# Attention in groups of four steps, with a contiguous copy of the queries for the maxima

## The edit

A new buffer (q_for_max) gets the high part of q once more, by a ScalarE copy that reorders its columns so that the 128 queries of a maxima tile lie side by side; the maxima read their weights there. Steps are placed in groups of four: the scores of four steps with the maxima at four places (before the first pass, after five, after ten and after all sixteen), then the values of the same four steps, with the projections after the second and the fourth. The ring of probabilities grows from five slots to six, and the other events move to fit.

```diff
--- before.py
+++ after.py
@@ -52,9 +52,10 @@
 
 
 STEPS = 2 * TPB
-RING = 5
+RING = 6
 CHUNK = HALF // P
 PASSES = 4
+GROUP = 4
 STAGE = STEPS * PAIRS
 QUAD = TPB // 2
 
@@ -70,37 +71,39 @@
         s0 = STEPS * u
         for s in range(STEPS):
             g = s0 + s
-            first = g // 2 * 2
+            first, n = g // GROUP * GROUP, g % GROUP
             for i in range(PASSES):
-                pe.append((first + 0.35 * (g % 2) + 0.08 * i, ("qk", u, s, i)))
-            act.append((first + 0.36 + 0.39 * (g % 2), ("exp", u, s)))
-            pe.append((first + 2 + 1.3 + 0.1 * (g % 2), ("pv", u, s)))
+                pe.append((first + 0.13 * (PASSES * n + i), ("qk", u, s, i)))
+            act.append((first + 0.13 * PASSES * (n + 1) - 0.05, ("exp", u, s)))
+            pe.append((first + 2.5 + 0.3 * n, ("pv", u, s)))
             half, kt = divmod(s, TPB)
             if kt > 1:
                 pool.append((g + 1.5, ("sum", u, half, kt)))
             elif kt == 1:
-                dve.append((g + 0.35, ("sum", u, half)))
+                dve.append((first + 2.5, ("sum", u, half)))
         for n in range(2 * TPB):
-            x = s0 - 10 + n // 2 * 2 + (0.7 if n % 2 else -0.05)
+            x = s0 - TPB + n // GROUP * GROUP + (-0.01, 0.64, 1.29, 2.09)[n % GROUP]
             pe.append((x, ("max", u, n // 2, n % 2)))
-            dve.append((x + 0.15, ("red", u, n // 2, n % 2)))
-        for x, kind, half in ((-16, "k", 0), (-14, "k", 1), (-12, "q", 0), (-8, "q", 1)):
-            pe.append((s0 + x + 0.9, (kind, u, half)))
-            act.append((s0 + x + 1.2, (kind, u, half)))
-            dve.append((s0 + x + 1.5, (kind, u, half)))
-        for x, half in ((-6, 0), (-4, 1)):
-            pe.append((s0 + x + 0.9, ("v", u, half)))
-            act.append((s0 + x + 1.2, ("v", u, half)))
-        for x, half in ((-2, 0), (6, 1)):
-            dve.append((s0 + x - 0.95, ("neg", u, half)))
-            sp.append((s0 + x - 0.9, ("row", u, half)))
+            dve.append((x + 0.1, ("red", u, n // 2, n % 2)))
+        for x, kind, half in ((-13.1, "k", 0), (-12.3, "k", 1), (-9.1, "q", 0), (-5.1, "q", 1)):
+            pe.append((s0 + x, (kind, u, half)))
+            act.append((s0 + x + 0.15, (kind, u, half)))
+            if kind == "q":
+                act.append((s0 + x + 0.25, ("qm", u, half)))
+            dve.append((s0 + x + 0.45, (kind, u, half)))
+        for x, half in ((-8.3, 0), (-4.3, 1)):
+            pe.append((s0 + x, ("v", u, half)))
+            act.append((s0 + x + 0.15, ("v", u, half)))
+        for x, half in ((0, 0), (8, 1)):
+            dve.append((s0 + x - 1.5, ("neg", u, half)))
+            sp.append((s0 + x - 1.4, ("row", u, half)))
         for x, half in ((8, 0), (16, 1)):
-            act.append((s0 + x + 1.55, ("o", u, half)))
-            pe.append((s0 + x + 2 + 1.5, ("den", u, half)))
-            act.append((s0 + x + 2 + 1.8, ("den", u, half)))
-            sp.append((s0 + x + 4.2, ("den", u, half)))
-            dve.append((s0 + x + 5.7, ("rcp", u, half)))
-            sp.append((s0 + x + 5.9, ("inv", u, half)))
+            act.append((s0 + x - 0.45, ("o", u, half)))
+            pe.append((s0 + x + 2.3, ("den", u, half)))
+            act.append((s0 + x + 2.45, ("den", u, half)))
+            sp.append((s0 + x + 2.5, ("den", u, half)))
+            dve.append((s0 + x + 4.25, ("rcp", u, half)))
+            sp.append((s0 + x + 4.3, ("inv", u, half)))
             pool.append((s0 + x + 8.6, ("norm", u, half)))
     for b in range(BATCH):
         before, here, after = STAGE * (b - 1), STAGE * b, STAGE * (b + 1)
@@ -109,26 +112,26 @@
         sp.append((before - STAGE + 30, ("edges", b)))
         for half in range(2):
             (pool if b > 0 else dve).append((before + 0.7 + 8 * half, ("conv", b, half)))
-            dve.append((before + 11.3 + 16 * half, ("stats", b, half)))
-        dve.append((before + 31.3, ("var", b)))
-        act.append((before + 31.8, ("sqrt", b)))
-        dve.append((before + 39.3, ("scale", b)))
+            dve.append((before + 6.9 + 8 * half, ("stats", b, half)))
+        dve.append((before + 22.9, ("var", b)))
+        act.append((before + 23.9, ("sqrt", b)))
+        dve.append((before + 30.9, ("scale", b)))
         for t in range(TPB):
-            act.append((before + 41.45 + 2 * (t // QUAD) + 0.01 * t, ("xn", b, t)))
+            act.append((before + 34.95 + 4 * (t // QUAD) + 0.01 * t, ("xn", b, t)))
         pool.append((before + 48.7, ("bias", b)))
         pool.append((before + 56.7, ("xs", b)))
-        for x, half in ((45.6, 0), (46.9, 1)):
+        for x, half in ((46.9, 0), (47.7, 1)):
             pe.append((before + x, ("xt", b, half)))
-            act.append((before + x + 0.3, ("xt", b, half)))
-        for x, kind, half in ((7.3, "fwd", 0), (13.8, "fwd", 1), (29.8, "both", 1), (43.3, "both", 0)):
+            act.append((before + x + 0.15, ("xt", b, half)))
+        for x, kind, half in ((38.9, "fwd", 0), (42.9, "fwd", 1), (46.9, "both", 1), (54.9, "both", 0)):
             dve.append((here + x, (kind, b, half)))
-        for x, half in ((54.9, 0), (62.9, 1)):
+        for x, half in ((62.9, 0), (63.7, 1)):
             pe.append((here + x, ("tp", b, half)))
-            dve.append((here + x + 0.6, ("tp", b, half)))
-        late = 12 if b == BATCH - 1 else 0
-        for x, half in ((14.9, 0), (22.9, 1)):
+            dve.append((here + x + 0.5, ("tp", b, half)))
+        late = 8 if b == BATCH - 1 else 0
+        for x, half in ((14.9, 0), (15.7, 1)):
             pe.append((after + x + late, ("out", b, half)))
-            dve.append((after + x + late + 0.6, ("out", b, half)))
+            dve.append((after + x + late + 0.5, ("out", b, half)))
     return [[e for _, e in sorted(todo, key=lambda x: x[0])] for todo in (pe, act, dve, pool, sp)]
 
 
@@ -284,6 +287,7 @@
         ql = [sb(f"q_lo{p}", [P, SEQ], F32R) for p in two]
         kh = [sb(f"k_hi{p}", [P, SEQ], F32R) for p in two]
         kl = [sb(f"k_lo{p}", [P, SEQ], F32R) for p in two]
+        qm = sb("q_for_max", [P, SEQ], F32R)
         vb = [sb(f"v{p}", [P, TPB, 2 * DHEAD]) for p in two]
         pr = sb("probs", [P, RING, 2 * HALF])
         ps = [sb(f"psum_keys{p}", [P, 2 * HALF]) for p in two]
@@ -321,7 +325,7 @@
         misc_full, copied, hi_done, lo_done = sem("misc_full"), sem("copied"), sem("hi_done"), sem("lo_done")
         s_full, exp_done, pv_done = sem("scores_full"), sem("exp_done"), sem("pv_done")
         max_full, red_done, neg_set = sem("max_full"), sem("red_done"), sem("neg_set")
-        first_sums, key_sums = sem("first_sums"), sem("key_sums")
+        first_sums, key_sums, qm_done = sem("first_sums"), sem("key_sums"), sem("qm_done")
         o_copied, rcp_done, norm_done = sem("o_copied"), sem("rcp_done"), sem("norm_done")
         den_in, inv_out, inv_in = sem("den_in"), sem("inv_out"), sem("inv_in")
         ids_in, w_in, later_in, edge_set = sem("ids_in"), sem("w_in"), sem("later_in"), sem("edge_set")
@@ -499,6 +503,13 @@
                             act.wait_ge(s_full, STEPS * (u - 1))
                         dst = (qh if kind == "q" else kh)[p]
                         nc.scalar.activation(dst[:, cols(part)], place(e), ACT.Copy).then_inc(hi_done, 1)
+                    elif kind == "qm":
+                        n = 2 * u + part
+                        act.wait_ge(hi_done, HI_DONE["q", u, part])
+                        if u > 0:
+                            act.wait_ge(max_full, TPB * (n - 1))
+                        nc.scalar.activation(qm[:, cols(part)].rearrange("p (t m) -> p m t", t=QUAD),
+                                             qh[p][:, cols(part)].bitcast(F32).rearrange("p (m t) -> p m t", t=QUAD), ACT.Copy).then_inc(qm_done, 1)
                     elif kind == "v":
                         act.wait_ge(misc_full, MISC_FULL[e])
                         if u >= 2:
@@ -658,10 +669,9 @@
                         if t == 0:
                             pe.wait_ge(hi_done, HI_DONE["k", u, kt])
                         if t % (TPB // 2) == 0 and kt == 0:
-                            pe.wait_ge(hi_done, HI_DONE["q", u, t // (TPB // 2)])
+                            pe.wait_ge(qm_done, 2 * u + t // (TPB // 2) + 1)
                         for a, r in enumerate(heads):
-                            queries = qh[p][r, cols(t // QUAD)][:, t % QUAD::QUAD]
-                            last = nc.tensor.matmul(max_tile(n)[:, a, :], queries, kh[p][r, cols(kt)], start=True, stop=True)
+                            last = nc.tensor.matmul(max_tile(n)[:, a, :], qm[r, t * P:(t + 1) * P], kh[p][r, cols(kt)], start=True, stop=True)
                         last.then_inc(max_full, 1)
                     elif kind == "pv":
                         g = STEPS * u + part
```

## What the kernel has to compute

```python
qkvt = x @ W_qkv
q, k, v, t = jnp.split(qkvt, 4, axis=-1)
q, k, v, t = map(to_heads, (q, k, v, t))
dots = jnp.einsum('bhid,bhjd->bhij', q, k) * scale
attn1 = jax.nn.softmax(dots, axis=-1)
out1 = jnp.einsum('bhij,bhjd->bhid', attn1, v)
tg = jnp.abs(pos[None, :] - pos[:, None])
attn2 = jnp.exp(-tg / e)
attn2 = attn2 / attn2.sum(-1)
out2 = jnp.einsum('ij,bhjd->bhid', attn2, t)
out = jnp.concatenate([out1, out2], axis=-1)
...
return out @ W_out + b_out
```

## Where the time went without the edit

| | before |
|---|---|
| time, median of 3 (lowest to highest) | 978.99 us (978.81 to 979.25) |
| the profiled execution: its time, its span | 981.09 us, 979.0 us |
| TensorE busy | 864.1 us (88%) |
| TensorE weight loads | 527.5 us (54%) |
| VectorE busy | 577.7 us (59%) |
| ScalarE busy | 446.9 us (46%) |
| GpSimd busy | 671.4 us (69%) |

### Its profile

One profiled execution on the slowest core, in us unless ns is written; L12 is line 12 of the kernel. 1 busy time (PEld: TensorE's weight loads), 2 busy tenths in 40 slices (PEclk: granted clock), 3 DMA queues, 4 the chain that ended last, 5 costly groups with the idle time before them and its releaser, 6 DMA issues. The chain is left out here.

```text
span 979.0 us, 16438 instructions
## 1 busy us (share of the span) xinstructions
PE 864.1 (88%) x5976; PEld 527.5 (54%) x5976; DVE 577.7 (59%) x850; ACT 446.9 (46%) x700; POOL 671.4 (69%) x399
## 2 busy tenths in 40 slices
PE   0789998999999989999999899999999965627996
PEld 0345554655566545555565455555655534417996
DVE  1567677665755676656557766575566404634664
ACT  1344564544444545445446544454445422504664
POOL 3638887777876868778667577776678750663675
PEclk9899999999999999999999999999999995557999
DMA  5200111000011110000000000000001015233331
GB/s 163 70 1 2 39 32 46 12 13 12 12 29 29 34 28 12 12 13 12 12 13 12 12 12 13 12 12 13 13 12 23 13 23 205 87 130 86 92 91 33
DMA packets 48633, 36.42 MB, mean 37 GB/s; under 512 B 32043, under 2 KB 39591, under 8 KB 48560
## 3 DMA queue, kind: packets, MB, share of 16 engines
q1 hardware_dynamic: 43728, 22.83, 9.3%
q0 software_dynamic: 4832, 12.63, 4.1%
HBM read 27.00 MB, written 8.10 MB: 36 GB/s over the span
## 5 line engine op out<-in xcount | busy, mean ns | idle before, releaser
L457 POOL TENSOR_TENSOR psum_keys<-psum_keys,probs 128x1024 f32<-128x1024 f32 x192 | 467.5, 2435 | 191.6 <-ACT probs L481 176.0
L534 DVE TENSOR_REDUCE mx<-max_scores 128x2 f32<-128x1024 f32 x252 | 308.0, 1222 | 227.6 <-PE max_scores L664 227.5
L481 ACT ACTIVATE probs<-scores 128x1024 f32<-128x1024 f32 x256 | 249.6, 1024 | 239.3 <-PE scores L646 239.2
L677 PE MATMUL values<-probs,v 128*64 128x512 f32 x1024 | 243.8, 597 | 0.0
L664 PE MATMUL max_scores<-k_hi,q_hi 64*128 64x512 f32 x504 | 133.8, 527 | 23.8 <-DVE mx L534 23.0
L664 PEld LDWEIGHTS max_scores<-k_hi,q_hi 64*128 64x128 f32 x504 | 78.2, 307 | 137.3 <-issue 83.6
L677 PEld LDWEIGHTS values<-probs,v 128*64 128x64 f32 x1024 | 70.5, 138 | 115.6 <-issue 108.1
L646 PE MATMUL scores<-max_rows,ones_rows 64*128 64x512 f32 x512 | 102.0, 395 | 0.0
L642 PE MATMUL scores<-q_lo,k_hi 64*128 64x512 f32 x512 | 101.7, 393 | 0.0
L640 PE MATMUL scores<-q_hi,k_hi 64*128 64x512 f32 x512 | 101.4, 392 | 0.0
L644 PE MATMUL scores<-q_hi,k_lo 64*128 64x512 f32 x512 | 101.0, 391 | 0.0
(11 more groups left out here) (143 smaller groups left out, 892.1 us busy)
## 6 DMA issues: line engine op xcount, KB each, us to landing
den<-den_inverse_rows SPq DMA_DIRECT2D x64, 128.0 KB, 3.0
xs<-sorted_rows SPq DMA_DIRECT2D x39, 129.0 KB, 2.1
expert_weights<-experts SPq DMA_DIRECT2D x8, 578.0 KB, 7.4
sorted_rows<-pad_row_s SPq DMA_DIRECT2D x9, 129.0 KB, 3.3
max_rows<-neg_max SPq DMA_DIRECT2D x64, 2.0 KB, 2.0
den_by_query<-den SPq DMA_DIRECT2D x64, 2.0 KB, 2.0
den_inverse_rows<-den_by_query SPq DMA_DIRECT2D x64, 2.0 KB, 1.8
out<-row_out,row_id POOLq DMA_INDIRECT x39, 2.6
```

The source lines that it names most:

```text
L457: nc.gpsimd.tensor_tensor(ps[half][:], ps[half][:], pr[:, g % RING, :], ALU.add).then_inc(key_sums, 1)
L481: nc.scalar.activation(pr[:, g % RING, :], s_ps[g % 2][:], ACT.Exp, scale=SCALE).then_inc(exp_done, 1)
L534: nc.vector.tensor_reduce(mx2[:, t, :, kt], max_tile(STEPS * u + 2 * t + kt), AX.X, ALU.max).then_inc(red_done, 1)
L677: last = nc.tensor.matmul(o_ps[r, :], vb[p][:, kt, r], pr[:, g % RING, cols(a)], start=(kt == 0), stop=(kt == TPB - 1))
```

## On the chip

Run time went up by 2.9%.

The changed kernel takes 1008.25 us (median of 4 runs, 1007.65 to 1009.8) against 979.12 us before (4 runs, 978.81 to 979.98): ratio 1.0292, 95% interval 1.0272 to 1.0313. It is slower by 29.1 us. The spans of the two profiled executions are 979.0 us before and 1006.1 us after, so the traces hold 27.1 us of it.

What follows compares the result with a forecast made beforehand. TensorE was taken to bound the kernel. To 979.12 us before, 0.30 us more in each of 63 groups added 19 us and the lead-in gave back about 4: 993 us, 8 times in 10 between 971 and 1004.

Steps and rivals of the forecast that it cites:

- The turn of a maximum: TensorE's score stretch of four steps: three of four maxima queue at 1.84 us a turn, making the stretch 5.96 us.
- Against what it was set: Four steps before: 5.28 us plus mean reduction wait 0.38, 5.66 us; hence 0.30 us more per group, 19 us.
- Values and projections take what they took: TensorE's values and projections, outside the score stretches: their time stays unchanged.
- The shorter lead-in: Ahead of the first score: eight maxima instead of ten give back about 4 us.
- The copy: New ScalarE copy fits under values and projections; contiguous weights cut the maxima's load from 0.31 to about 0.20 us.
- The way to the other side: Maxima's weights loaded ahead of the wait: turn about 1.7 us, group 5.5, kernel near 969 us; chance of faster 0.23.

## Looking back

### Why the prediction was half right

The direction and the mechanism were right; the size, 993 us with 971 to 1004, was too small by half: 14 us forecast, 29.1 us measured. A score stretch below is the sixteen score passes of four steps (before: twice the eight of two steps) with their maxima, from the first of them to the first matmul of values or projections.

**The turn of a maximum: right, and the main cause.** The kernel got slower because maxima that now follow each other inside one score stretch wait on TensorE for VectorE to reduce the one before, in their one buffer. The prediction said that three of four maxima would queue so, each with a turn of 1.84 us from load through reduction to release, and that the stretch would last 5.96 us. Measured were 1.82 us and 5.89 us. That this wait makes the kernel slower was shown by shortening the reductions: with the maximum taken over half of the keys, a reduction falls from 1222 ns to 692, the score stretch from 5.89 us to 5.06 and the changed kernel from 1008.25 to 955.27 us, while the same cut saves the kernel before only 13 us. With the contiguous copy in both orders, groups cost 40.1 us over pairs with whole reductions and 4.5 us with halved ones.

**Against what it was set: the step that failed.** To the four steps before, the prediction added the mean wait for a reduction: 5.28 us for two plain pairs and 0.38 as a share of the 23.8 us that TensorE waited, 5.66 us in all, and so charged 0.30 us a group, 19 us. That takes it that all these old waits vanish, for which it gave no reason. About as much stayed: leaving out the first group, the stretches out of the ordinary exceeded the common length by some 24 us before and still do by 22 us after. Three of them do by 5.3 to 6.5 us each, where the norm of the next batch holds VectorE or the row of negated maxima comes late, and three by 1.46 us, where ScalarE's square root and its table loads delay an exponential. So part of it has a new cause: no pass waited for the row before, three do after (10.1 us). The plain difference, 5.89 against 5.26, is 0.63 us a group and 38 us over 61 groups, twice the 19 that were charged.

**"Values and projections take what they took": wrong by 12.5 us, in the kernel's favour.** Gathered for four steps, they and the other small jobs fell from 374.8 us to 362.3 in sum; values of four steps with two projections take 5.31 us after, against twice 2.73 before. Without this gain, which was not foreseen, the forecast would have missed by more.

**The shorter lead-in: wrong sign.** Eight maxima instead of ten ahead of the first score were to give back 4 us. Before, the two extra ones stood in the shadow of the transfer of the first row of negated maxima. After, the fifth of the eight maxima that this row needs starts at 47.98 us instead of 43.70, behind a projection of the queries and one of the values; the row is ready to leave 3.3 us later, TensorE waits 1.65 us for it, and the first exponential comes 1.4 us later, not 4 us earlier. The first group's score stretch then takes 10.4 us, where the two pairs before took 7.4. From 54 to 63 us TensorE's granted clock was 0.50 there (the 1.2 GHz level), after waits among the lead-in maxima; before, it was 0.50 from 54 to 57 us and 1.00 from 58 to 63 us (2.4 GHz).

**The copy: right.** It was said to fit under values and projections and to shorten the load. The copy takes 1.13 us of ScalarE, 32 times, and the load fell from 0.31 to 0.19 us. Put into the pairs of before without the grouping (with one projection of the queries moved ahead to give it time) it made the kernel faster, 968.16 us against 979.9.

**The sum.** Of the profiled difference, score stretches give +40.4 us (about 38 from the plain stretches, 3 from the first group, about -1 elsewhere), values and the other jobs -12.5, an earlier start of the first stretch -0.6: 27.3 us, of 27.1 us in the span. The prediction had 19 - 4 = 15 us, written as 14. The way to the other side, loads ahead of the wait and a turn of 1.7 us (969 us, where the 4 us of the lead-in were left out), did not occur: the load of a waiting maximum starts with its matmul.

What stays open: no run took the waits of once a batch away alone. That they are about as large after as before is read from the traces. Nor was the grouping taken apart from the sixth slot of the ring and the small events that moved with it. The run that set the maxima apart cut the plain score stretches from 5.89 to 5.27 us in all, but the kernel took 1010.04 us: the row of negated maxima came later and was waited for (18.5 us instead of 10.1), a group's first maximum waited 4.6 us for VectorE once in each of three batches, and projections waited 7.1 us for VectorE instead of 3.7. It shows that the distance of the maxima sets the length of the stretch, not that this order would pay.

### What to carry to other kernels

Work that passes through a single buffer to another engine and back needs a whole turn (here 1.82 us) of other work between two uses; packing like work together, to switch the array less often between kinds of matmul, also takes away the work that hid it. When a new steady wait is set against the old kernel, compare the undisturbed stretches of both, and let the old waits vanish from the sum only where each one's cause is seen to go. Take the two halves of a change apart early: here the copy alone was worth 12 us and the grouping cost 40.

### What the runs showed of the hardware

After TensorE's wait of 4.83 us for the row of negated maxima in the changed kernel, which ended at 351.35 us, the granted clock was 0.50 from 351.0 to 356.0 us (the 1.2 GHz level): passes started every 0.43 us instead of 0.23. In a plain group, with its waits of a third of a microsecond (404 to 416 us), it stayed at 1.00 (2.4 GHz). So this long wait cost more than its own length, and the short ones there did not.

In the changed kernel two of VectorE's operations on 128 x 8 elements, at 343.62 and 346.07 us, took 2.21 and 2.25 us while GpSimd added its running sums (from 340.93 for 7.37 us). Others of the same shape took 0.17 us. The Trainium skill (SBUF — State Buffer, "Terms") says that VectorE and GpSimd share a pair of ports by a lock that is held for a whole instruction and blocks the loser; the durations fit that, about one of GpSimd's sums of 2.44 us each, but no run here took GpSimd's sums away.
